# All four transfers of a pair's row maxima issued by SyncE, none by Pool

### Which function is being tuned?

```python
def _L0_attn_ref(x, wq, bq, wk, bk, wv, bv, wo, bo):     # 16 heads of 8
    q, k, v = (proj(wq, bq), proj(wk, bk), proj(wv, bv))
    scores = jnp.einsum('bhqd,bhkd->bhqk', q, k) * scale
    attn = jax.nn.softmax(scores, axis=-1)
    out = jnp.einsum('bhqk,bhkd->bhqd', attn, v)
    return jnp.einsum('bld,ed->ble', out.transpose(0, 2, 1, 3).reshape(B, L, D), wo) + bo
...
x = L0_attn_x                                            # (16, 512, 128)
x = x + 0.5 * _L0_ffn_ref(_layernorm(x), ...)            # ternary weights, exact gelu
x = x + _L0_attn_ref(_layernorm(x), ...)
x = x + 0.5 * _L0_ffn_ref(_layernorm(x), ...)
```

### What was edited?

Pool issues no transfer of maxima. SyncE issues all four of a pair, one behind the other, and the two semaphores of SyncE's transfers now count all four; Pool's own semaphores go.

```diff
-        m_by_pool = sems("m_by_pool", GROUPS * PAIRS)
...
         def wait_max(e, v):
-            e.wait_ge(m_in[v % 2], M_IN // 2 * (v // 2 + 1))
-            e.wait_ge(m_by_pool[v], M_IN // 2)
-
-        def max_transfer(e, v, n, landed):
+            e.wait_ge(m_in[v % 2], M_IN * (v // 2 + 1))
+
+        def max_transfer(e, v, n):
...
-            e.dma_start(to[:, :, n, :], m_turned[n * BLOCK:n * BLOCK + 2 * PARTS * T, v % 2, :]).then_inc(landed, 16)
+            e.dma_start(to[:, :, n, :], m_turned[n * BLOCK:n * BLOCK + 2 * PARTS * T, v % 2, :]).then_inc(m_in[v % 2], 16)
...
             def load_max(v):
                 e.wait_ge(m_flipped, v + 1)
-                for n in range(2):
-                    max_transfer(e, v, n, m_in[v % 2])
+                for n in range(P // BLOCK):
+                    max_transfer(e, v, n)
...
-            def send_max(v):
-                e.wait_ge(m_flipped, v + 1)
-                for n in range(2, P // BLOCK):
-                    max_transfer(e, v, n, m_by_pool[v])
...
             split_max(0)
             clear_rows(B, q_rows, slice(NG, NG + 1))
             clear_rows(B, q_rows, slice(NG + 1, NG + 2))
-            send_max(0)
             split_max(1)
             low_of_whole(B, 0, q_parts, att[B].q_lo)
-            send_max(1)
             clear_rows(B, k_rows, slice(NG + 2, NG + 3))
             add_to_v(A)
             split_max(2)
             clear_rows(B, k_rows, slice(GROUPS - 1, GROUPS))
-            send_max(2)
             low_of_whole(B, 1, k_parts, att[B].k_lo)
...
             for v in range(3, GROUPS * PAIRS):
                 split_max(v)
-                send_max(v)
```

### Where does the old version spend its time?

The page is one execution under the profiler, slowest core; times in us unless marked ns, Lnnn a source line. Parts: engine busy times, 40 slices in busy tenths (PEclk is TensorE's granted clock), DMA queues, the critical chain, the costliest instruction groups (busy, mean ns, idle before and its releaser), DMA issues.

```text
span 139.8 us, 3031 instructions; the slowest of 8 cores (138.8 to 139.8 us)
## 1 busy us (share of the span) xinstructions
PE 131.2 (94%) x1044; PEld 73.2 (52%) x1044; DVE 108.5 (78%) x202; ACT 105.1 (75%) x206; POOL 68.6 (49%) x117
## 2 busy tenths in 40 slices
PE   4969999989989999999999989999999999999992
PEld 4948998565643334333334334334333444359891
DVE  0694456899999898999999999899899516658711
ACT  4268346988999888888888887888789599953660
POOL 7749992689799876446313323133133221402500
DMA  3950000221231231322131112221000000000012
GB/s 77 266 166 0 5 0 9 46 74 40 59 75 49 57 77 25 68 69 58 43 76 32 46 44 62 56 49 35 0 3 5 5 3 0 0 2 5 0 75 75
DMA packets 5895, 6.42 MB, mean 46 GB/s; under 512 B 2584, under 2 KB 3320, under 8 KB 5880
## 3 DMA queue, kind: packets, MB, share of 16 engines
q1 hardware_dynamic: 4856, 6.16, 17.1%
q0 software_dynamic: 1024, 0.07, 0.6%
HBM read 1.78 MB, written 0.52 MB: 16 GB/s over the span
## 4 chain that ended last, share of the span: by engine, by line
PE 47%; DVE 33%; issue 8%; POOL 8%; DMA 3%; DVEq 0%; POOLq 0%
DVE row_max L675 27%; PE shared L963 11%; PE st_bank L944 6%; PE st_bank L867 5%; PE s_pair L974 3%; PE s_pair L921 3%; DMA res<-in_x 3%; PE st_bank L1035 3%; PE shared L867 3%; PE st_bank L873 2%; PE s_pair L839 2%; POOL q_rows L234 1%; DVE m_turned L682 1%; PE s_pair L845 1%; POOL k_rows L328 1%
## 5 line engine op out<-in xcount | busy, mean ns | idle before, releaser
L675 DVE TENSOR_REDUCE row_max<-s_pair 128x2 f32<-128x1024 f32 x64 | 76.2, 1216 | 3.5 <-PE s_pair L921 2.7
L490 ACT ACTIVATE probs<-st_bank 128x512 f32<-128x512 f32 x122 | 65.9, 605 | 11.3 <-PE st_bank L944 7.2
L944 PE MATMUL st_bank<-q_rows,k_rows 64*128 64x512 f32 x122 | 44.3, 445 | 0.9 <-DMA q_rows<-m_turned 0.6
L921 PE MATMUL s_pair<-k_rows,q_rows 64*128 64x512 f32 x128 | 43.1, 454 | 0.6 <-DVE k_rows L631 0.4
L963 PE MATMUL shared<-probs,v_aug 128*32 128x256 f32 (+1 forms) x456 | 39.0, 417 | 0.1
L944 PEld LDWEIGHTS st_bank<-q_rows,k_rows 64*128 64x128 f32 x122 | 18.3, 184 | 25.5 <-ACT probs L490 19.0
L234 POOL DMA_DIRECT2D q_rows<-m_turned x32 | 18.6, 582 | 14.2 <-DVE m_turned L682 14.0
L963 PEld LDWEIGHTS shared<-probs,v_aug 128*32 128x32 f32 x456 | 9.2, 108 | 19.0 <-ACT probs L490 13.2
L921 PEld LDWEIGHTS s_pair<-k_rows,q_rows 64*128 64x128 f32 x128 | 17.0, 184 | 3.9 <-DVE row_max L675 1.4
L366 POOL CAST m_stage<-row_max 128x8 fp32r<-128x8 f32 x16 | 3.0, 190 | 25.4 <-DVE row_max L675 25.4
L434 ACT ACTIVATE h<-s_pair,const 128x512 f32<-128x512 f32 x12 | 7.7, 692 | 5.9 <-PE s_pair L845 3.6
(11 more groups left out here) (140 smaller groups left out, 166.7 us busy)
## 6 DMA issues: line engine op xcount, KB each, us to landing
q_rows<-q_parts SPq DMA_DIRECT2D x28, 64.0 KB, 2.0
k_rows<-k_parts SPq DMA_DIRECT2D x28, 64.0 KB, 2.0
const<-in_consts SPq DMA_DIRECT2D x1, 640.0 KB, 7.0
res<-in_x SPq DMA_DIRECT2D x2, 256.0 KB, 3.9
h<-in_w SPq DMA_DIRECT2D x2, 256.0 KB, 4.9
q_rows<-m_turned SPq DMA_DIRECT2D x32, 2.0 KB
q_rows<-m_turned POOLq DMA_DIRECT2D x32, 2.0 KB, 1.7
out<-res SPq DMA_DIRECT2D x1, 256.0 KB, 2.0
```

Of the source, the lines that this page charges most:

```text
L490: e.activation(probs[:, v % PROB_SLOTS, kt, s, :], ring_bank(n)[:, :], ACT.Exp, scale=SCALE)\
L675: e.tensor_reduce(row_max[:, v % 2, :, t], score_bank(n)[:, :, :], AX.X, ALU.max).then_inc(s_used, 1)
L921: i = e.matmul(score_bank(n)[:, s, :], q_rows[rows, g, hh, t * P:(t + 1) * P], k_rows[rows, g, hh, :], start=True, stop=True)
L944: e.matmul(ring_bank(n)[:, :], k_rows[rows, g, hh, kt * P:(kt + 1) * P], q_rows[rows, g, hh, :], start=True, stop=True).then_inc(bank_fill ...
```

### What were the times without the change?

| | |
|---|---|
| time, median of 3 runs | 142.08 us (141.88 to 143.72) |
| the profiled execution: time, span of the slowest core | 141.56 us, 139.8 us |
| busy, share of the span: PE, DVE, ACT, POOL | 94%, 78%, 75%, 49% |
| `row_max` on DVE | x64, mean 1216 ns |
| maxima transfers issued by SP / by Pool | 32 / 32, 2.0 KB each |
| issue of one on SP / on Pool, median | 547 ns / 581 ns |
| issue to landing, median: maxima (given for Pool's alone) | 1.7 us (1.6 to 3.4) |
| issue to landing, median: 64 KB loads | 2.0 us |
| PE waiting for a maxima transfer | 0.6 us, 1 time |

### What was expected?

It took PE, DVE and ACT as near-equal bounds in attention (about 1.2 us a unit each), so PE stalls are hard to win back: 142.1 + 1.5 (start) + 0.3 (steady) - 0.3 (Pool) = 143.6 us, 142.0 to 145.6 in 8 of 10.

### Did it help?

New time over old: 1.0246, so slower.

The changed kernel takes 146.06 us (median of 6 runs, 145.69 to 146.37), the kernel before, run beside it, 143.38 us (141.88 to 143.72). The ratio of their runs is 1.0246, with a 95% interval of 1.0207 to 1.0285: slower. (The two medians alone give 146.06 / 143.38 = 1.019.) The profiled execution took 146.37 us, its slowest core, core 0, a span of 144.6 us; a time is the slowest core's span and 1.8 us.

The account below looks back on a forecast made before the run.

Parts of the forecast that it names:

- Direction: Whole kernel: forecast slower, 143.6 us from 142.1; chance 0.20 of over 2% slower, 0.78 within 2%, 0.02 faster.
- the waits at the start: Start of attention: PE waits 0.5 us at pair 0, about 1.1 at pair 1, up to 0.5 at pair 2; about 1.5 us.
- In steady attention: Later pairs: fourth transfer lands at 93.9 us, wanted at 94.40; odd pairs lose some tenths, even pairs have room; 0.3 us.
- as much as four units take: Start of attention: SP needs 4.9 us for a pair, the time of four units, so pair 2 may add up to 0.5 us.
- the sum: Whole kernel: 142.1 us before, plus 1.5 at the start, plus 0.3 in steady attention, less 0.3 given back: 143.6 us.
- Given back by Pool: Pool drops 32 issues of 0.58 us, mostly in idle time; early ones delay splits DVE waited 0.35 us for; 0.3 us off.
- The way to a faster kernel: Attention: SP's transfers land sooner than Pool's, PE waits for none, its 0.58 us and DVE's 0.35 go: 141.2 us; no separate chance.

Follow-up runs that it names:

- the first experiments: Four runs on one chip: changed kernel with half the row loads (1.000), small loads (1.0151), fill on Pool (1.0166); kernel before, changed for pairs 0 and 1 (1.0123).

### Why was the prediction wrong?

The main cause of the measured loss: SyncE's issuing has no slack left in early attention, so the pair's maxima are sent late and TensorE waits for them. SyncE now issues eight transfers for a pair of heads (four of maxima, four loads of rows) at about 0.6 us each, 4.9 us, where the maxima of the kernel before came 4.6 to 5.7 us apart. Between pairs 4 and 5 (counted from 0) a fill and a slow load come on top: 7.5 us of issuing in 5.7 us. On the slowest core TensorE waited 0.4, 1.0, 0.3 and 1.8 us for maxima, on the eight cores 1.06 to 1.76 us at pair 5 alone. With two of the four row loads left out, and all four maxima transfers still on SyncE, the kernel took as long as before the change (ratio 1.000). With two idle issues added to SyncE in the old kernel, and Pool's two kept, it was slower (ratio 1.0103). The median core span went from 139.8 to 143.25 us.

- **Direction, and the waits at the start: right.** The prediction added 1.5 us for the first three pairs, since the fourth transfer of a pair is issued later and pushes the next loads and sends back. With the change made for the first two pairs alone, TensorE waited 0.4 and 1.0 us (for pair 2, which was given up to 0.5 us, seven of eight cores of the changed kernel did not wait); the median core span grew by 1.8 us, of which 1.2 us show at full clock (four core spans).
- **The step that failed: "In steady attention", 0.3 us for all later pairs.** It read one pair whose send began right behind its turned maxima, at 90.46 us, and took the odd pairs to lose some tenths each. It left out what SyncE does between 50 and 60 us. There the old kernel already spent 6.4 us from the sends of pair 4 to those of pair 5, as a fill of 0.55 us comes on top and two of the loads took 2.79 us together instead of 1.2, for maxima 5.7 us apart, and sent pair 5 0.7 to 1.0 us late without a wait. Two more issues made it 7.5 us, 1.8 us late, and a wait of 1.06 to 1.35 us on six cores. On the other two, the slowest among them, SyncE was still 1.0 and 0.6 us late at pair 4 from an earlier slow load, and TensorE waited 1.76 and 1.67 us: the prediction had found that SyncE needs 4.9 us for a pair, "as much as four units take", but did not follow beyond pair 2 what that does to a delay. The waits beyond the start cost 143.25 - 141.6 = 1.65 us on the median core, their lower clock included, where 0.3 stood in the sum; at full clock it is the same 142.45 - 140.8 = 1.65 us, but of two and four core spans. From pair 7 on nothing was lost: the odd pairs there did not even cost the tenths.
- **Not in the sum at all: TensorE's clock.** On the slowest core the granted clock fell to 0.50 (the 1.2 GHz level) behind two of the new waits, and 46 of 48 core spans had a mean clock under 0.995; of the kernel before, 19 of 96 on the chip of the first experiments. With TensorE kept busy by idle products in the waits, 1 of 32 did, and the median core gained 1.0 us (143.25 to 142.25). In the time, 145.52 us against 146.06 and, in a repeat on another chip, 145.67, the gain is not clear of the noise. The Trainium skill, "TensorE: Matmul & The Clock Gate", section "HAM oscillation — how this bites in real kernels", says that TensorE left idle by waits for DMA can be throttled and start the next work cold; the slowest core's trace agrees, with a clock of 1.00 at 41 us, while it waited, and 0.50 from 43 us, behind a wait of 1.0 us.
- **Given back by Pool, 0.3 us: the wait went, and it did not matter.** VectorE's wait of 0.35 us for Pool's split at 47.45 us is gone, but TensorE waits for SyncE by then.
- **The way to a faster kernel, SyncE's transfers landing so much sooner that TensorE waits for none: did not happen.** Pair 1's fourth was issued at 40.83 and TensorE went on at 42.44, 1.6 us later, about the 1.7 us of Pool's.
- **The size.** Forecast were 1.5 us on 142.08, a ratio of 1.011; measured 1.0246. The time before was 143.38 us in six runs, 1.3 us above the median of the first three, which moves the forecast to 144.9 us, still 1.2 us short of 146.06. The loss itself is known no better than that: 2.7 us by the two medians here, 1.9 us (143.76 to 145.67) where both kernels ran again on another chip.

It is not bytes: with the loads cut to 4 KB from 64 KB the kernel took 145.85 us. The Trainium skill, "DMA: Bandwidth & Descriptors", section "Issuing engines are not separate DMA queues", says that issuing from several engines saves only the sequencer's time to initiate, "which is usually small relative to the DMA itself". The traces agree on what is saved, and this is a case where it decides: 0.6 us beside a landing of 1.6 us, eight times in 4.9 us.

Left open: why single issues on SyncE take 1.6 to 2.2 us. With the fill moved to Pool such an issue came just behind it (four issues in 4.03 us instead of 2.27), so most of it goes with the fill, though two loads at the old place still took 1.91 us; others, as at 47.7 and 98.9 us on the slowest core, have no fill near. And the spread of about 2 us between cores at full clock was not looked into.

### What carries over to other kernels?

Before moving transfers to one engine, add up what it issues in a period, loads and small copies alike, at its time for an issue and not by bytes, and compare with the period. Do so for every period, the odd ones above all: SyncE's 26.6 us of waiting over 16 pairs looked ample, but only 5.6 us of it lay in an early stretch of seven pairs, to which the change added some 8 us, and in one of them the old kernel was already 0.7 to 1.0 us late. An engine that runs late without a wait behind it is a warning that a trace of before gives. A new wait of about 1 us on a busy TensorE can cost more than itself, by the clock behind it (1.0 us on the median core here).

### What did the runs show that was not expected?

- In the kernel before, too, cores at a lower clock end later. Those at full clock have a median span of 139.6 us, those with a mean clock of about 0.976 have 141.5 us. As the time is the slowest core's, the two runs with all eight cores near full clock took 141.76 and 142.38 us, the others 142.7 to 143.8 us on the chip of the first experiments. The trace that the prediction was read from was of the first kind, with mean clocks of 0.998 to 1.000.
- Two cores of the changed kernel waited alike at 41 us, 1.0 us each, and core 3 fell to 0.50 where core 7 stayed at 1.00. TensorE's low clock is likely behind such a wait, not certain.
- The low clock lets SyncE catch up: while TensorE works at half its clock, the next maxima come later (of the changed kernel those of pair 3 came 6.0 to 7.3 us after those of pair 2 on the seven cores with a low clock there, 5.4 us on core 7; with the idle products 5.2 us on six of eight cores, against SyncE's 4.9 us for a pair). So the two losses stand in part for each other.
- An issue on SyncE costs the same 0.6 us for 2, 4 and 64 KB.
- The fill delays SyncE's issues even when Pool issues it: 4.03 us for four instead of 2.27.
